# Attention steps regrouped on all engines, and the experts' down product moved into the experts' own PSUM bank

### What does this kernel compute?

```python
# second layer, cut (H = 16 heads of HD = 128, 4 key/value heads, D = 256;
# E = 64 experts of inner size 96, each token goes to 4 of them)
q = _rope((x @ Wq) by heads); k = _rope((x @ Wk) by heads); v = (x @ Wv) by heads
scores = jnp.einsum('bkgqd,bksd->bkgqs', qg, k) * scale + causal
attn = jax.nn.softmax(scores, axis=-1)
s = jnp.einsum('bkgqs,bksd->bkgqd', attn, v) by rows @ Wo
for each expert: gate, up = split(x @ w1.T); out += (silu(gate) * up @ w2.T) * its weights
x = x + s * silu(out)
```

### What was edited?

On TensorE a half of a tile now runs two transposed groups, then an expert product or the output product, then two groups of scores, then values; a tile's third and fourth groups follow in the same manner. Values of a tile's first two groups stay in its second half, the others go into the next tile's first half. The output product comes right behind the two transposes of the second half (behind the scores and the down product where a tile has one group). The down product writes columns 256 to 511 of the experts' bank MB in place of SIDE, and the next expert's transposes wait until it has been read. ScalarE's and VectorE's orders are changed to go with this, and the softmax of a pass's second half tile is put earlier for tiles of one or two groups. The amount of work stays as it was.

```diff
 def own_values(t):
-    return (groups(t) + 1) // 2
+    return min(2, groups(t))
...
 def expert_turns(n):
 
     j = n % RAW
+    if n or kind != FIRST:
+        pe.wait_ge(ym_ready, p * TPP + n)
     pe.wait_ge(moe_loaded[j], (p * (TPP // RAW) + n // RAW + 1) * 48)
     for k in range(KD):
         last = nc.tensor.transpose(ps[MB][:, k * P:(k + 1) * P], xr[:, j, k * P:(k + 1) * P], ident)
...
     last.then_inc(moe_ready, 1)
 
 def expert_down(n):
-    bk = side_bank(("D", n))
     pe.wait_ge(hidden_ready, p * TPP + n + 1)
-    nc.tensor.matmul(bk[:, 0:D], hm[:, :], w2T[:, n % RAW, :], start=True, stop=True).then_inc(moe_ready, 1)
+    nc.tensor.matmul(ps[MB][:, KD * P:KD * P + D], hm[:, :], w2T[:, n % RAW, :], start=True, stop=True).then_inc(moe_ready, 1)
+
+def left_values(t):
+    return range(own_values(t), groups(t))
 
 for t in range(NT):
     w0, w1 = HPP * t, HPP * t + 1
     tiles, own = tiles_at(kind, t), groups(t)
     following = groups(t + 1) if t + 1 < NT else 0
-    left = range(own_values(t - 1), groups(t - 1)) if t else range(0)
-
-    for g in range(max(own, following)):
-        if g in left:
+
+    if t == 0 and kind != FIRST:
+        for g in left_values(NT - 1):
+            values(p - 1, NT - 1, g)
+    for g in range(min(2, own)):
+        turn_probs(w0, g)
+    if own > 1 or t == 0:
+        for n in tiles[:1]:
+            expert_up(n)
+    for g in range(min(2, following)):
+        scores(p, w0 + HPP, g)
+    if own == 1 and t:
+        for n in tiles[:1]:
+            expert_up(n)
+    if t:
+        for g in left_values(t - 1):
             values(p, t - 1, g)
-        if g < own:
-            turn_probs(w0, g)
-        if g < following:
-            scores(p, w0 + HPP, g)
-        if g == up_after(kind, t):
-            for n in tiles[:1]:
-                expert_up(n)
-    if t == 0 and kind != FIRST:
-        for g in range(own_values(NT - 1), groups(NT - 1)):
-            values(p - 1, NT - 1, g)
     for n in tiles[:-1]:
         expert_down(n)
+    for g in range(2, own):
+        turn_probs(w0, g)
+    for n in tiles[:-1]:
         expert_turns(n + 1)
+    for g in range(2, following):
+        scores(p, w0 + HPP, g)
     for job in queries_at(kind, t):
         next_query(job)
-    if t == 0 and kind != FIRST:
-        project_out(-1)
     if t == NT - 1 and kind != LAST:
         scores(p, WPP, 0)
 
-    for g in range(max(own, following)):
-        if g < own:
-            turn_probs(w1, g)
-        if g < following:
-            scores(p, w1 + HPP, g)
-        if 1 <= g <= own_values(t) and own > 1:
-            values(p, t, g - 1)
-        if g == 1 and own > 1:
+    for g in range(min(2, own)):
+        turn_probs(w1, g)
+    if own > 1:
+        project_out(t - 1)
+        for n in tiles[1:] or tiles:
+            if len(tiles) == 2:
+                expert_up(n)
+            else:
+                expert_down(n)
+    for g in range(min(2, following)):
+        scores(p, w1 + HPP, g)
+    if own == 1:
+        for n in tiles:
+            expert_down(n)
+        if t or kind != FIRST:
             project_out(t - 1)
-        if g == up_after(kind, t):
-            for n in tiles[1:]:
-                expert_up(n)
-    for n in tiles[-1:]:
+    for g in range(min(2, own_values(t))):
+        values(p, t, g)
+    for g in range(2, own):
+        turn_probs(w1, g)
+    for n in tiles[1:]:
         expert_down(n)
+    for g in range(2, following):
+        scores(p, w1 + HPP, g)
+    for g in range(2, own_values(t)):
+        values(p, t, g)
+    if t == NT - 1 and kind != LAST:
+        scores(p, WPP + 1, 0)
     for n in tile_after(kind, t):
         expert_turns(n)
-    if own == 1:
-        if t:
-            project_out(t - 1)
-        values(p, t, 0)
-    if t == NT - 1 and kind != LAST:
-        scores(p, WPP + 1, 0)
 if kind == LAST:
-    for g in range(own_values(NT - 1), groups(NT - 1)):
+    for g in left_values(NT - 1):
         values(p, NT - 1, g)
     project_out(NT - 1)
 
...
 
                     if n >= 2 or kind != FIRST:
                         act.wait_ge(moe_stored[n % 2], (p * (TPP // 2) + n // 2) * 16)
-                    nc.scalar.activation(ym[:, n % 2, :], ps[SIDE][:, 0:D], ACT.Copy).then_inc(ym_ready, 1)
+                    nc.scalar.activation(ym[:, n % 2, :], ps[MB][:, KD * P:KD * P + D], ACT.Copy).then_inc(ym_ready, 1)
 
                 for t in range(NT):
                     w0, w1 = HPP * t, HPP * t + 1
                     if kind == FIRST and t == FEW:
 
                         act.wait_ge(scattered, 16 * NT * TOP)
-                    if own == 1:
+                    if t == 0 and kind != FIRST:
                         softmax(p, w1)
-                    for g in range(own):
+                        outputs(-1)
+                    for g in range(min(2, own)):
                         turned(w0, g)
-                        if own > 1 and g == (1 if own > 2 else 0):
-                            softmax(p, w1)
-                        if g == up_after(kind, t) and g < own - 1:
-                            for n in tiles[:1]:
-                                expert_gate(n)
-                    if t or kind != FIRST:
+                    if own <= 2 and t:
                         outputs(t - 1)
-                    if up_after(kind, t) == own - 1:
-                        for n in tiles[:1]:
-                            expert_gate(n)
+                    for n in tiles[:1]:
+                        expert_gate(n)
+                    if t > 0 and groups(t - 1) > 2:
+                        softmax(p, w1)
+                    if own > 2:
+                        outputs(t - 1)
+                    for n in tiles[:-1]:
+                        expert_out(n)
+                    for g in range(2, own):
+                        turned(w0, g)
+                    for n in tiles[:-1]:
+                        expert_rows(n + 1)
                     if t == SPLIT_WQ and kind != LAST:
                         query_weights(p + 1)
-                    for n in tiles[:-1]:
-                        expert_out(n)
-                        expert_rows(n + 1)
                     for job in queries_at(kind, t):
                         next_query(job)
 
                     more = t + 1 < NT or kind != LAST
-                    if own == 1 and more:
+                    if own == 1:
                         softmax(p, w0 + HPP)
-                    for g in range(own):
+                    for g in range(min(2, own)):
                         turned(w1, g)
-                        if g == 1 and more:
-                            softmax(p, w0 + HPP)
-                        if g == up_after(kind, t):
-                            for n in tiles[1:]:
-                                expert_gate(n)
-                    for n in tiles[-1:]:
+                    if own == 1:
+                        softmax(p, w1 + HPP)
+                    if len(tiles) == 2:
+                        expert_gate(tiles[1])
+                    if own > 1 and more:
+                        softmax(p, w0 + HPP)
+                    if len(tiles) == 1:
+                        expert_out(tiles[0])
+                    if own == 2:
+                        softmax(p, w1 + HPP)
+                    for g in range(2, own):
+                        turned(w1, g)
+                    for n in tiles[1:]:
                         expert_out(n)
                     for n in tile_after(kind, t):
                         expert_rows(n)
...
                     tiles, own = tiles_at(kind, t), groups(t)
                     following = groups(t + 1) if t + 1 < NT else 0
 
-                    for g in range(max(own, following)):
-                        if g < following:
-                            move_scores(p, w0 + HPP, g)
-                        if g < own:
-                            rest(w0, g)
-                        if g == up_after(kind, t):
-                            for n in tiles[:1]:
-                                expert_hidden(n)
-                    if t == 0 and kind != FIRST:
-                        add_heads(-1)
+                    if own == 1:
+                        move_scores(p, w0 + HPP, 0)
+                    for g in range(min(2, own)):
+                        rest(w0, g)
+                    if own > 1:
+                        for n in tiles[:1]:
+                            expert_hidden(n)
+                    for g in range(1 if own == 1 else 0, min(2, following)):
+                        move_scores(p, w0 + HPP, g)
+                    if own == 1:
+                        for n in tiles:
+                            expert_hidden(n)
+                    for g in range(2, own):
+                        rest(w0, g)
+                    for g in range(2, following):
+                        move_scores(p, w0 + HPP, g)
                     if t == SPLIT_WQ and kind != LAST:
                         query_weights(p + 1)
```

(69 more changed lines are left out.)

### What did one profiled run look like?

The page is one execution under the profiler, slowest core; times in us unless marked ns, Lnnn a source line. Parts: engine busy times, 40 slices in busy tenths (PEclk is TensorE's granted clock), DMA queues, the critical chain, the costliest instruction groups (busy, mean ns, idle before and its releaser), DMA issues.

```text
span 2296.3 us, 39006 instructions
## 1 busy us (share of the span) xinstructions
PE 1942.6 (85%) x12104; PEld 1663.3 (72%) x12104; DVE 1395.5 (61%) x3505; ACT 988.6 (43%) x2005; POOL 679.4 (30%) x657
## 2 busy tenths in 40 slices
PE   6889797952689989988998998899889889998981
PEld 4758484831578878877887787788778878887871
DVE  6675767677666556645664564566456546655575
ACT  3333141320345545544553454455445545554551
POOL 1202020203722343242222323422322243242355
PEclk9989898975899999999999999999999999999995
DMA  7320303033322221141112113211211321111223
GB/s 277 143 101 0 110 0 110 0 135 129 126 87 59 60 78 40 40 126 55 42 30 70 40 40 109 65 49 30 70 40 40 96 84 43 40 54 52 81 69 116
DMA packets 124649, 168.72 MB, mean 73 GB/s; under 512 B 14464, under 2 KB 93072, under 8 KB 123920
## 3 DMA queue, kind: packets, MB, share of 16 engines
q1 hardware_dynamic: 111168, 132.39, 18.4%
q0 software_dynamic: 12448, 33.59, 4.2%
q10 hardware_dynamic: 816, 0.14, 0.1%
HBM read 101.05 MB, written 65.01 MB: 72 GB/s over the span
## 4 chain that ended last, share of the span: by engine, by line
PE 68%; DVE 15%; issue 10%; POOL 3%; ACT 3%; DMA 1%; DVEq 0%; POOLq 0%; SPq 0%; ACTq 0%
PE bank L958 17%; PE score_banks L903 13%; PE score_banks L944 5%; PE bank L970 5%; PE bank L985 4%; DVE ptl L1798 3%; PE bank L944 3%; PE bank L991 2%; DVE prob L1751 2%; PE score_banks L752 2%; DVE s L1790 1%; PE bank L874 1%; PE bank L875 1%; PE bank L876 1%; POOL rows L1364 1%
## 5 line engine op out<-in xcount | busy, mean ns | idle before, releaser
L958 PE MATMUL bank<-pth,vh 128*128 128x256 f32 x1088 | 328.8, 302 | 72.0 <-DVE ptl L1798 72.0
L1751 DVE TENSOR_SCALAR_CACHE_REDUCE prob<-score_banks 128x512 f32<-128x512 f32 (+3 forms) x256 | 164.0, 640 | 311.0 <-PE score_banks L903 243.3
L1206 ACT ACTIVATE pth<-score_banks 128x512 fp32r<-128x512 f32 (+3 forms) x432 | 234.5, 545 | 237.5 <-PE score_banks L944 236.5
L1189 ACT ACTIVATE prob<-prob,negmax 128x128 f32<-128x128 f32 (+15 forms) x256 | 306.5, 1197 | 37.9 <-DVE prob L1751 24.4
L958 PE MATMUL bank<-pth,vl 128*128 128x256 f32 x1088 | 310.6, 285 | 0.0
L958 PE MATMUL bank<-ptl,vh 128*128 128x256 f32 x1088 | 309.9, 285 | 0.0
L1751 DVE TENSOR_SCALAR_CACHE_REDUCE prob<-score_banks,negmax 128x512 f32<-128x512 f32 (+3 forms) x384 | 247.8, 645 | 86.5 <-PE score_banks L903 49.9
L903 PE MATMUL score_banks<-kh,qh 128*128 128x512 f32 (+3 forms) x640 | 284.3, 444 | 7.5 <-DVE ql L506 7.5
L958 PEld LDWEIGHTS bank<-pth,vh 128*128 128x128 f32 x1088 | 209.2, 192 | 111.1 <-issue 105.2
L1339 POOL DMA_DIRECT2D scratch_slot_y<-ym x128 | 71.1, 556 | 727.7 <-ACT ym L1226 723.9
L1798 DVE TENSOR_TENSOR ptl<-score_banks,pth 128x512 fp32r<-128x512 f32 (+3 forms) x432 | 268.2, 622 | 26.2 <-ACT pth L1206 26.2
(11 more groups left out here) (321 smaller groups left out, 4109.1 us busy)
## 6 DMA issues: line engine op xcount, KB each, us to landing
w1T<-in_L_ffn_gate_up_proj SPq DMA_DIRECT2D x128, 192.0 KB, 2.5
scratch_slot_x<-zero SPq DMA_DIRECT2D x64, 256.0 KB, 2.1
xr<-scratch_slot_x SPq DMA_DIRECT2D x128, 128.0 KB, 2.8
scratch_slot_y<-ym POOLq DMA_DIRECT2D x128, 128.0 KB, 2.7
w2T<-in_L_ffn_down_proj SPq DMA_DIRECT2D x128, 96.0 KB, 2.6
scratch_khi<-khi SPq DMA_DIRECT2D x4, 1024.0 KB, 4.3
scratch_klo<-klo SPq DMA_DIRECT2D x4, 1024.0 KB, 7.4
scratch_vhi<-vhi SPq DMA_DIRECT2D x4, 1024.0 KB, 5.7
```

What stands on the lines that cost most here:

```text
L958: last = nc.tensor.matmul(ps[OB][:, 0:HPP * P], v[:, b, :], pt[:, b].rearrange("p i q -> p (i q)"), start=(b == 0 and x == 0), stop=(b == ...
L1189: nc.scalar.activation(row, row, ACT.Exp, bias=negmax[:, w % 2:w % 2 + 1], scale=-1.0, accum_out=rowsum[:, t % 4, i:i + 1]).then_inc(p_rea ...
L1206: nc.scalar.activation(pth[:, 4 * g:4 * g + n, i, :], turn_bank(w, g)[:, 0:n * P].rearrange("p (b q) -> p b q", q=P), ACT.Copy).then_inc(p ...
L1751: V.tensor_scalar(prob[:, w % 2, g * BLK:g * BLK + part.shape[1]], part, -1.0, m if g else None, ALU.mult, ALU.min, accum_out=m).then_inc( ...
```

### How fast was the old version?

| | |
|---|---|
| time, median of 3 | 2299.99 us (2299.0 to 2300.59) |
| profiled execution | 2298.15 us, span 2296.3 us |
| busy PE / PEld | 1942.6 us (85%) / 1663.3 us (72%) |
| busy DVE / ACT / POOL | 1395.5 us (61%) / 988.6 us (43%) / 679.4 us (30%) |
| chain that ended last | PE 68%, DVE 15%, issue 10%, POOL 3%, ACT 3%, DMA 1% |

### What happened to the run time?

Faster: a run takes 3.6% less time than it did.

The new kernel takes 2215.64 us (2210.53 to 2222.23, median of 4) against 2299.49 us (2295.84 to 2300.59) beside it: a ratio of 0.964, 95% interval 0.9612 to 0.9667, so 84 us less. The profiled execution took 2222.23 us with a span of 2220.5 us, the slowest of the four; that of before took 2298.15 us.

A forecast was written before the change was run, and what follows sets the result against it. TensorE was taken to bound the attention passes, with only its idle time to win: 46.9 us of the bank and 48 of the 72.0 make 95, less some 15 for new waits, so 2300 - 80 = 2220 us, range 2180 to 2265.

The forecast's parts named there:

- 46.9 us for the PSUM bank: TensorE's waits at the shared bank, 39.9 us (down product) and 7.0 (output product), go once the down product leaves it.
- two thirds of the 72.0 us: Values products' waits for the low part of the last transposed group, 72.0 us in 100 waits: 48 us saved.
- 15 us given back in new waits: New waits, for the later half's softmax or the expert's copied rows, should give back some 15 us.
- the later half's softmax: One of two named sources of new waits, with the expert's copied rows; together some 15 us.
- The step that failed: Products and scores between a half's transposes and values let ScalarE and VectorE finish the low parts: 48 us.
- a third of it to tiles of one group: Part of the 72.0 us not counted as saved: one-group tiles have little to put between transposes and values.
- the other side: Transposes and scores outrun ScalarE and two score banks: 184 us of waits against 119 saved, 2365 us; slower, chance 0.10.

The follow-up runs named there:

- the two-swap kernel: Old kernel with VectorE's low parts ahead of the score moves and TensorE's output product ahead of the first values, down product in SIDE: 2199.11 us, ratio 0.9556.

### Why the time came out as forecast, and where the reasons missed

The forecast was 2220 us (2180 to 2265), the time 2215.64. The sum held: two large waits of TensorE were the whole of the gain, and the terms came out as sized. They were 46.9 us for the PSUM bank that the output product and the experts' down product shared (46.9 measured), two thirds of the 72.0 us in which the values products waited for ptl, the low part of the transposed probabilities (49.8 measured against 48), and 15 us given back in new waits (15.2 measured). Two of the reasons did not hold, so that the sizes came out is in part luck. Of the new waits only those for ScalarE's copies of the expert's rows (7.9 and 1.1 us) are of a kind that was named; no wait for the later half's softmax appeared.

**The main cause is an order on VectorE.** The forecast said that the values waited for the low parts of the transposed probabilities because TensorE had too little to do in between, and that putting the output product, the down product and scores there would hide them. In the old kernel that time was nearly there already. In one tile TensorE came to the values at 1252.71 and the high part was ready at 1252.13, but VectorE made the low part at 1252.84, behind a 0.69 us move of the next tile's scores that was less urgent; without the move it would have ended at about 1252.9 (an estimate: 1252.22, where the move began, and 0.69). With that one pair turned round in the old kernel it took 2244.92 us, 56 us less; the wait for ptl fell from 72.0 to 32.9 us, and 15.2 us of TensorE's busy time went as well. With the pair turned back in the new kernel it took 2301.97 us, no better than before the change, and that wait was 95.5 us. In one tile of that run VectorE stood idle for 3.38 us ahead of such a move, with the high part ready. The step that failed is the one that credited this part of the gain to TensorE's order alone: VectorE's was taken as following, and it led.

**Work in between is needed, but it was not what was missing.** With the output product, the down product and the scores put ahead of the transposes, the new kernel took 2370.24 us and the wait for ptl was 129.7 us, 107.5 more than the 22.2 of the new kernel. Another 34.3 us were waits of the output product, which there stood right behind the query products in the same bank, for ScalarE's copy of them.

**The second cause is a distance, not a bank.** The forecast took the 46.9 us from the down product leaving the bank that it shares with the output product. In the old kernel it stood right behind the output product and waited for VectorE's two additions from that bank, 1.00 us together (1256.44 to 1257.44). With the down product back in that bank, at the end of the half, the new order took 2218.26 us, and the wait was 7.2 us in place of 39.9: scores and values now stand between the two products, time enough for the additions. With the bank changed alone in the old order the kernel took 2334.38 us, 33 us more than before, since the next expert's transposes, right behind the down product, waited 73.0 us for ScalarE's copy of it. "Perfetto Trace Analysis" of the Trainium skill, section "Matmuls", advises rotating independent groups through different PSUM banks so that reading one out overlaps the next. The runs here bear out its aim (no wait for VectorE's additions was left once the down product had left their bank), and the 73.0 us show that a bank whose next user stands right behind is no gain.

**Both small causes together are the whole gain.** The old kernel with the low parts ahead of the moves and the output product ahead of the first values, everything else as it was, took 2199.11 us, with 19.8 us of waits for ptl and 9.7 of the down product for the additions. These two waits give 82.4 us, and TensorE's busy time fell by 24.3 us.

**What remains of the wait for ptl lies elsewhere than said.** The forecast left a third of it to tiles of one group in general. In a steady pass of the new kernel the wait is 0.4 us; 14.1 of the 22.2 us lie in the first pass and 5.6 in the last.

**The fear that the other side rested on did not come true.** Two transposes and two score groups in a row were to outrun the two score banks, with two waits in each of 128 tiles. The scores waited for VectorE 15 times, 5.3 us in all.

What stays open is the last 16.5 us between the two-swap kernel and the new one. In a steady pass their idle time is alike (8.5 and 9.8 us), their busy time is not (185.01 and 188.01 us), and the granted clock is 0.98 against 0.97. A small part of it is a second stretch at the low clock in most passes of the new kernel, shown below. With the new order and the down product back in the old bank a pass has no such stretch, and TensorE is still busy 187.30 us. So most of the 3 us goes with the new order and not with the clock; what in it, no run took apart.

### What carries over to other kernels?

When the engine that sets the time waits for another, read what the other engine did just before the piece that was waited for: if its input was ready and something less urgent stood ahead, that order is the first thing to change. A wait on a shared buffer can be removed by distance as well as by a second buffer; before a product is moved to another bank, look who uses that bank next. Test each part of a regrouping alone, as the parts may cancel.

### What did the runs show of the hardware?

In both kernels a steady pass has a stretch at a lower clock at its head, around two idle stretches of TensorE (3.0 and 2.5 us in a pass of the old kernel, 2.7 each in one of the new). Most passes of the new kernel have another one later. TensorE's output product at 1206.65 waited 1.95 us for ScalarE's copy of a query, which came late because the copy before it was still being rotated on GpSimd. Granted clock by stretch around that wait (bounds, length, then busy time and instructions of PE, PEld, DVE, ACT and POOL, granted clock, DMA share, GB/s):

```profile
1204.00:1207.00 3.00, 1.05 (x6) 0.63 (x6) 0.57 (x2) 1.08 (x3) 2.66 (x4) 1.00 0.14 25
1207.00:1208.00 1.00, 0.79 (x5) 0.39 (x3) 0.57 (x2) 1.00 (x6) 0.92 (x2) 1.00 0.89 326
1208.00:1209.00 1.00, 1.00 (x7) 1.00 (x8) 0.95 (x2) 0.25 (x1) 1.00 (x1) 0.79 0.59 136
1209.00:1210.00 1.00, 1.00 (x7) 1.00 (x6) 0.02 (x1) 0.38 (x1) 0.92 (x2) 0.50 0.71 227
1210.00:1211.00 1.00, 1.00 (x4) 0.81 (x4) 0.00 (x0) 0.77 (x2) 0.92 (x2) 0.50 0.19 67
1211.00:1212.00 1.00, 1.00 (x6) 0.90 (x5) 0.39 (x1) 0.00 (x0) 0.92 (x1) 0.50 0.00 0
1212.00:1213.00 1.00, 1.00 (x11) 1.00 (x10) 0.78 (x3) 0.23 (x2) 0.83 (x2) 1.00 0.00 0
```

The clock stood at 0.50, the lower of its two levels (1.2 GHz), for three stretches of a microsecond while TensorE was busy throughout, and a score product of 512 columns took 0.63 us in place of 0.40. The new kernel has seven such waits, of 1.93 to 2.00 us each; five were followed by a fall of this kind (at 812, 1010, 1208, 1406 and 1799 us), those that ended at 1602.29 and 1987.91 by none. In the old kernel the 1.30 us wait that ended at 1257.50 was followed by no fall: the granted clock was 1.00 from 1257.20 to 1265.20. With the new order and the down product back in the old bank the waits for the query's copy were 1.1 us at most, and no steady pass had the later stretch. So such a wait can cost more than its own length, but the wait alone does not decide it; its 1.95 us are all that a sum of waits counts for it.
